# First attention: order of rows, maxima and keys in the odd slots, and of the prologue

## The edit

The normalised rows are made by `scalar_tensor_tensor` with the scale broadcast as a second tensor, first in the odd slots. In the odd slots TensorE transposes them ahead of the last keys, computes the next maxima ahead of the values, and turns its own output last. Of the eight key tasks of a group, 2, 5, 1 and 0 stand in its four slots where 2, 4, 1 and 1 stood. In the prologue, key tasks 2 and 3 are rotated wholly on VectorE, the keys' weights are split earlier, part of the first context is loaded later, and the numbers of `idle_products` change. The core of the diff:

```diff
-    KEYS, LATE_KEYS = {0: range(4, 8), 1: range(8, 11), 2: range(12, 14), 3: range(14, 16)}, {1: range(11, 12)}
+    KEYS, LATE_KEYS = {0: range(4, 8), 1: range(8, 11), 2: range(14, 16)}, {1: range(11, 14)}
     for q in range(1, B // 4 - 1):
         n = 8 + 8 * q
-        KEYS[4 * q], KEYS[4 * q + 1], LATE_KEYS[4 * q + 1] = range(n, n + 2), range(n + 2, n + 5), range(n + 5, n + 6)
-        KEYS[4 * q + 2], KEYS[4 * q + 3] = range(n + 6, n + 7), range(n + 7, n + 8)
+        KEYS[4 * q], KEYS[4 * q + 1], LATE_KEYS[4 * q + 1] = range(n, n + 2), range(n + 2, n + 5), range(n + 5, n + 7)
+        KEYS[4 * q + 2] = range(n + 7, n + 8)
...
-    MADE = (1, 2, 3)
+    MADE, WHOLE = (1,), (2, 3)
...
 # SyncE
-        load_context(0)
+        load_context(0, (0,))
...
-        load_context(1)
-        load_mask(1)
+        load_mask(1)
+        load_context(0, (1,))
+        load_context(1)
...
 # VectorE: normalised_rows
+            steps.link(nc.vector.scalar_tensor_tensor(scale[:], kept[p % 2][:], -1.0, rstd[p % 2][:], ALU.is_ge, ALU.mult))
             for j in range(2):
-                steps.did(nc.vector.tensor_scalar(scale[:, j:j + 1], kept[p % 2][:, j:j + 1], -1.0, rstd[p % 2][:, j:j + 1],
-                                                  ALU.is_ge, ALU.mult))
-            steps.wait()
-            for j in range(2):
-                last = nc.vector.tensor_scalar(xhat[:, j, :], x[:, 2 * p + j, :], mv[p % 2][:, j, 0:1], scale[:, j:j + 1],
-                                               ALU.subtract, ALU.mult)
+                last = nc.vector.scalar_tensor_tensor(xhat[:, j, :], x[:, 2 * p + j, :], mv[p % 2][:, j, 0:1],
+                                                      scale[:, j:j + 1].broadcast_to([S, D]), ALU.subtract, ALU.mult)
...
+        def whole_keys(n):
+            ...
+            steps.did(nc.vector.tensor_tensor(flat4(spare), flat4(bank[:, 0:QK]), rope[:, 3:4, 0:KL].broadcast_to(shape), ALU.mult))
+            steps.link(nc.vector.tensor_tensor(flat4(bank[:, 0:QK]), flat4(bank[:, 0:QK]), rope[:, 2:3, 0:KL].broadcast_to(shape),
+                                               ALU.mult))
+            steps.link(nc.vector.stream_shuffle(turned_keys, spare, mask=[lane ^ 1 for lane in range(32)]))
+            nc.vector.tensor_tensor(out, view(bank[:, 0:QK]), view(turned_keys), ALU.subtract).then_inc(
+                a_free[TASK[name][0]], 1)
...
 # VectorE: prologue
-        for n in range(4):
-            (first_keys if n in MADE else rope_keys)(n)
+        rope_keys(0)
+        first_keys(1)
+        whole_keys(2)
+        whole_keys(3)
         masks(1, 1)
         normalised_rows(1)
+        dve.wait_ge(keys_split, 1)
+        nc.vector.tensor_tensor(wk_lo[:], wk[:], wk_hi[:].bitcast(F32), ALU.subtract).then_inc(keys_split, 1)
         maxima(0, 0, 0)
         split_turned(("C",))
         split_turned(("X", 1))
-        dve.wait_ge(keys_split, 1)
-        nc.vector.tensor_tensor(wk_lo[:], wk[:], wk_hi[:].bitcast(F32), ALU.subtract).then_inc(keys_split, 1)
...
 # VectorE: odd slot
-                for n in keys_in(b)[:2]:
-                    rope_keys(n)
                 if more_pre(p):
                     masks(p + 2, P)
+                    normalised_rows(p + 2)
+                for n in ahead:
+                    rope_keys(n)
                 residual(b - 1)
-                for n in keys_in(b)[2:]:
+                if more_pre(p) and ahead:
+                    split_turned(("X", p + 2))
+                for n in behind:
                     rope_keys(n)
...
+                if more:
+                    maxima(b + 1, 1 - P, 0)
+                if more_pre(p) and not ahead:
+                    split_turned(("X", p + 2))
                 normalise(b)
...
-                if more:
-                    maxima(b + 1, 1 - P, 0)
...
-                if more_pre(p):
-                    normalised_rows(p + 2)
                 for n in late_keys(b):
                     rope_keys(n)
-                if more_pre(p):
-                    split_turned(("X", p + 2))
...
 # ScalarE: prologue
+        nc.scalar.copy(wk_hi[:], wk[:]).then_inc(keys_split, 1)
         cast_keys(0)
         transposed(("C",))
         transposed(("X", 1))
         fold_in(0)
-        nc.scalar.copy(wk_hi[:], wk[:]).then_inc(keys_split, 1)
...
 # TensorE: prologue
-        idle_products(40)
+        idle_products(44)
...
-        idle_products(10)
+        idle_products(22)
         score_maxima(0, 0, 0)
         transposes(("C",))
         transposes(("X", 1))
+        idle_products(6)
         turn_maxima(0, 0, 0)
-        pe.wait_ge(keys_split, 2)
...
 # TensorE: even slot
                 all_scores(b, P, j)
+                if first:
+                    pe.wait_ge(keys_split, 2)
                 project_queries(p + 1, (0, 1))
...
                 project_queries(p + 1, (2,))
                 score_maxima(b + 1, P, 1)
+                for n in even_keys(b)[:-1]:
+                    project_keys(n)
                 project_queries(p + 1, (3,))
...
-                for n in keys_in(b):
+                for n in even_keys(b)[-1:]:
                     project_keys(n)
...
 # TensorE: odd slot
-                few = len(keys_in(b)) < 2 and u is not None
+                ahead, behind = odd_keys(b)
                 all_scores(b, P, j)
                 turn_out(b - 1)
-                for n in keys_in(b)[:2]:
+                for n in ahead:
                     project_keys(n)
-                if few:
+                if u is not None and not ahead:
                     project_values(u, 0)
                 out_projection(b - 1)
-                for n in keys_in(b)[2:]:
+                if more_pre(p):
+                    transposes(("X", p + 2))
+                for n in behind:
                     project_keys(n)
+                score_maxima(b + 1, 1 - P, 0)
                 for r in range(3):
                     values(b, P, j, r)
-                if u is not None and not few:
-                    project_values(u, 0)
-                score_maxima(b + 1, 1 - P, 0)
+                turn_maxima(b + 1, 1 - P, 0)
                 if u is not None:
+                    if ahead:
+                        project_values(u, 0)
                     project_values(u, 1)
-                turn_out(b)
-                turn_maxima(b + 1, 1 - P, 0)
                 for n in late_keys(b):
                     project_keys(n)
-                if more_pre(p):
-                    transposes(("X", p + 2))
+                turn_out(b)
```

More of the change, by code:

```diff
@@ L518, in pa_tasks @@
             if b % 2 == 0:
-                yield from queries[:2] + tasks(front_keys(b)) + queries[2:] + values + tasks(keys_in(b))
+                yield from (queries[:2] + tasks(middle_keys(b)) + queries[2:3] + tasks(even_keys(b)[:-1]) + queries[3:] + values
+                            + tasks(even_keys(b)[-1:]))
+                continue
+            ahead, behind = odd_keys(b)
+            rows = [("X", p + 2)] if p + 2 < PAIRS else []
+            if ahead:
+                yield from tasks(ahead) + rows + tasks(behind) + values + tasks(late_keys(b))
             else:
-                yield from tasks(keys_in(b)) + values + tasks(late_keys(b)) + ([("X", p + 2)] if p + 2 < PAIRS else [])
+                yield from values[:1] + rows + values[1:]
     TASK, count = {}, [0, 0]
@@ L528, in layer0_attention, with keys_roped @@
     HI = {name: i + 1 for i, name in enumerate(name for name in TASK if name[0] in "XC")}
-    MADE = (1, 2, 3)
+    MADE, WHOLE = (1,), (2, 3)
+    def keys_roped(n):
+        return n if n <= 2 else max(2, n - 2)
     def empty(engine, name):
@@ L642, in load_mask, with load_context @@
             sp.dma_start(mask_in[p % 2][:], t["mask0"][2 * p:2 * p + 2].rearrange("b s k -> s b k")).then_inc(masks_in[p % 2], 16)
-        def load_context(c):
+        def load_context(c, parts=(0, 1)):
             rows = t["ctx"].rearrange("b k d -> (b k) d")
-            sp.dma_start(ctx_in[c % 2][:, 0:2, :], rows[QK * c:QK * c + 256].rearrange("(i r) d -> r i d", r=128)).then_inc(
-                contexts_in[c % 2], 16)
-            sp.dma_start(ctx_in[c % 2][0:QK - 256, 2, :], rows[QK * c + 256:QK * c + QK]).then_inc(contexts_in[c % 2], 16)
+            if 0 in parts:
+                sp.dma_start(ctx_in[c % 2][:, 0:2, :], rows[QK * c:QK * c + 256].rearrange("(i r) d -> r i d", r=128)).then_inc(
+                    contexts_in[c % 2], 16)
+            if 1 in parts:
+                sp.dma_start(ctx_in[c % 2][0:QK - 256, 2, :], rows[QK * c + 256:QK * c + QK]).then_inc(
+                    contexts_in[c % 2] if c > 0 else context_end_in, 16)
         def place_values(u):
@@ L743, in gpsimd @@
         for n in range(4):
-            rope_keys(n)
+            if n not in WHOLE:
+                rope_keys(n)
         def slot(b, p, P, j, more):
@@ L752, in slot @@
                     rope_turn(p + 1, 1 - P, 1)
-                for n in front_keys(b):
```

(57 more changed lines are left out.)

10 lines of the change are left out of this document (6 added, 4 removed).

## The computation

```python
# q = layernorm(x), k = v = ctx_1024; 16 heads of 64; mask [32, 128, 77]
Q = (q @ Wq).reshape(b, ql, 16, 64)
K = (k @ Wk).reshape(b, kl, 16, 64)
V = (v @ Wv).reshape(b, kl, 16, 64)
Q, K = rope(Q), rope(K)
attn = einsum('bqhd,bkhd->bhqk', Q / 8, K)
attn = where(mask[:, None, :, :] == 0, -1e9, attn)
attn = softmax(attn, axis=-1)
x = x + einsum('bhqk,bkhd->bqhd', attn, V).reshape(b, ql, 1024) @ Wo
# then x += ffn0(layernorm(x)); x += attention1(layernorm(x), ctx); x += ffn1(layernorm(x))
```

## The kernel as it stood

| | us |
|---|---|
| median of 3 runs (lowest, highest) | 728.15 (726.73, 728.23) |
| the profiled execution's own time | 727.17 |
| its span | 725.3 |
| TensorE busy | 681.5 (94%) |
| VectorE busy | 531.1 (73%) |
| ScalarE busy | 387.0 (53%) |
| GpSimd busy | 433.1 (60%) |
| TensorE's waits, 60 to 410 us: for normalised rows | 3.9 in 7 |
| the same stretch: scores for a bank of shuffled keys | 2.5 in 4 |
| the same stretch: maxima for cast keys | 0.9 in 1 |
| before 60 us: maxima for cast keys | 3.7 in 1 |
| before 60 us: scores for the keys' low half | 2.6 in 1 |

### Profiler output for the unedited kernel

One profiled execution on the slowest core, in us unless ns is written; L12 is line 12 of the kernel. 1 busy time (PEld: TensorE's weight loads), 2 busy tenths in 40 slices (PEclk: granted clock), 3 DMA queues, 4 the chain that ended last, 5 costly groups with the idle time before them and its releaser, 6 DMA issues.

```text
span 725.3 us, 23490 instructions
## 1 busy us (share of the span) xinstructions
PE 681.5 (94%) x9246; PEld 570.5 (79%) x9251; DVE 531.1 (73%) x1649; ACT 387.0 (53%) x846; POOL 433.1 (60%) x560
## 2 busy tenths in 40 slices
PE   8699999999999999999999989999999999998775
PEld 6488788888888888888889868788888888875444
DVE  5666676767667678567677645777888878877996
ACT  2325345444453533544435453566666766766896
POOL 3567856766586586496488333456565555632675
PEclk9889999999999999999999999999999999999999
DMA  9401012011011101101101020000000000000011
GB/s 266 125 11 58 2 38 61 7 36 45 17 45 45 35 3 45 36 26 36 36 6 31 31 78 7 7 11 7 11 6 4 9 4 4 4 1 2 24 44 51
DMA packets 26767, 23.82 MB, mean 33 GB/s; under 512 B 7149, under 2 KB 23357, under 8 KB 26681
## 3 DMA queue, kind: packets, MB, share of 16 engines
q1 hardware_dynamic: 25864, 22.25, 10.9%
q10 hardware_dynamic: 816, 0.36, 0.2%
HBM read 10.25 MB, written 2.10 MB: 17 GB/s over the span
## 4 chain that ended last, share of the span: by engine, by line
PE 75%; DVE 13%; POOL 5%; issue 3%; ACT 3%; DMA 1%; SPq 0%; ACTq 0%; DVEq 0%
PE bank L1261 7%; PE bank L1219 7%; PE bank L1241 7%; PE bank L1883 6%; PE bank L1117 5%; PE bank L1223 4%; PE bank L1916 4%; PE bank L1118 4%; PE bank L1119 4%; PE bank L1252 3%; PE bank L1901 2%; DVE a_am L873 2%; DVE f_h_max L2133 2%; PE bank L1168 2%; PE bank L1857 1%
## 5 line engine op out<-in xcount | busy, mean ns | idle before, releaser
L722 POOL TENSOR_TENSOR a_turned<-a_turned,a_rope 128x512 f32<-128x512 f32 x63 | 81.8, 1298 | 50.1 <-DVE a_turned L826 50.1
L723 POOL TENSOR_TENSOR a_qr<-a_straight,a_turned 128x512 f32<-128x512 f32 x64 | 81.5, 1273 | 4.9
L1002 ACT CAST a_qb<-a_qr 128x512 bf16<-128x512 f32 x64 | 40.0, 624 | 69.2 <-POOL a_qr L723 69.2
L823 DVE TENSOR_TENSOR a_straight<-bank,a_rope 128x512 f32<-128x512 f32 x63 | 43.2, 685 | 34.5 <-PE bank L1119 33.4
L1219 PE MATMUL bank<-a_qr,a_kr 64*77 64x128 f32 x960 | 62.2, 278 | 5.1 <-DVE a_wk_lo L918 2.6
L1241 PE MATMUL bank<-a_vs,a_probs 77*64 77x65 f32 x2048 | 66.8, 223 | 0.0
L1241 PEld LDWEIGHTS bank<-a_vs,a_probs 77*64 77x64 f32 x2048 | 62.4, 137 | 4.5 <-issue 1.3
L734 POOL TENSOR_TENSOR a_k_turned<-a_k_turned,a_rope 128x308 f32<-128x308 f32 x61 | 47.9, 786 | 25.9 <-DVE a_k_turned L836 25.9
L1261 PE MATMUL bank<-a_wo,a_oTn 128*128 128x128 f32 x512 | 62.7, 276 | 0.6 <-ACT a_oTn L1027 0.6
L1219 PEld LDWEIGHTS bank<-a_qr,a_kr 64*77 64x77 f32 x960 | 54.3, 148 | 10.2 <-issue 7.4
L1261 PEld LDWEIGHTS bank<-a_wo,a_oTn 128*128 128x128 f32 x512 | 60.4, 192 | 1.5 <-ACT a_oTn L1027 0.8
(11 more groups left out here) (274 smaller groups left out, 1945.1 us busy)
## 6 DMA issues: line engine op xcount, KB each, us to landing
a_vs<-a_stage SPq DMA_DIRECT2D x16, 312.8 KB
out<-x_all SPq DMA_DIRECT2D x16, 128.0 KB, 1.8
x_all<-in_x_dram SPq DMA_DIRECT2D x7, 256.0 KB, 5.8
a_vs<-a_stage SPq DMA_DIRECT2D x4, 308.8 KB
a_mask_in<-in_mask SPq DMA_DIRECT2D x16, 77.0 KB, 5.6
a_wv<-in_ctx SPq DMA_DIRECT2D x16, 77.0 KB
a_ctx_in<-in_ctx SPq DMA_DIRECT2D x8, 128.0 KB
a_vs<-a_stage SPq DMA_DIRECT2D x4, 211.2 KB
```

Source lines behind the costliest of these rows:

```text
L722: steps.link(nc.gpsimd.tensor_tensor(tv, tv, rope[:, 1:2, :].broadcast_to([128, 4, S]), ALU.mult))
L723: nc.gpsimd.tensor_tensor(qr[P][:, 2 * k:2 * k + 2, :, :].rearrange("p t j s -> p (t j) s"), sv, tv, ALU.subtract if made else ALU.add).th ...
```

## Forecast, written ahead of the run

TensorE was taken to bound the first attention, so only its idle time and the prologue's slow clock could pay: 728.15 - 5.5 (prologue) - 1 (later slots) = 721.6 us, range 716.5 to 726.5.

## On the chip

The edit saved 1.2% of the run time.

The changed kernel takes 719.52 us against 728.19 us before, 8.7 us less; the ratio is 0.9878 with a 95% interval of 0.9847 to 0.9908. One of its four executions, with a mean granted clock of 0.654, took 917.95 us and is left out of that ratio; the other three took 719.26 to 719.62. The profiled execution took 719.26 us, its span is 716.7 us.

What follows compares the result with a forecast made beforehand.

Steps and rivals of the forecast that it cites:

- 5.5 us for the prologue: Prologue: net gain of 5.5 us from earlier first scores and full clock, after what slot 0 gives back.
- The split of the key weights: Prologue: scores wait for the low half, made last, 33.81 to 35.05 us; making it before the first maxima ends that.
- The two keys on VectorE: Prologue: moving two of four key tasks from GpSimd to VectorE ends the wait for keys about 1.7 us sooner.
- The clock: Prologue, 30 to 40 us: longer filler brings full clock, 1.8 us back on 32 score products, about 0.7 on fold products.
- the start of the first scores: Prologue: turned maxima near 31.3 us after VectorE's rows, low half and maxima, scores right behind, 3.7 us earlier.
- What slot 0 gives back: Slot 0: some gain lost as VectorE turns keys more slowly than TensorE projects them; 0.7 us by the sums.
- The later slots: Slots after the prologue: 3.9 us and 1 us of waits gone, 4 us of new waiting, net gain 1 us.
- The wait of the rows: Later slots: the 0.55 us wait of the row transposes goes in seven slots, 3.9 us.
- the normalised output is late: Slots without keys: maxima and row split delay normalising on VectorE, TensorE waits 0.6 us in seven slots, 4 us lost.
- the 2.5 us in which the scores waited for a bank: Later slots: some of the key waits go, counted as 1 us gained.
- The way to the other side: TensorE waits 0.6 us in 15 odd slots, prologue clock falls, leaving 3 us gain: 729.3 us; slower given 0.07.

Runs made afterwards that it cites:

- slot 29's exchange: Maxima put ahead of the next layer's first statistics on VectorE in slot 29; with the changed prologue, on the kernel before: 720.18 us against 727.28.

## Afterwards

### Why the kernel became 8.7 us faster, and where the forecast of 6.5 us was off

**The main cause is the prologue, 7.3 us**, measured with the prologue's part of the change alone (720.81 us against 728.11, interval 4.8 to 9.0); the new slots alone gave 1.7 us (726.40). The traces bear it out: with the prologue alone the value products of slot 0 start 7.57 us sooner than before, and those of slot 28 still 7.55. I had forecast 5.5 us for the prologue and 1 us for the slots; the direction and the main path were right, the prologue's sum was too small.

**The split of the key weights.** I argued that the first scores waited for the low half, made last, and that all of that wait was exposed. Right: with only this split moved ahead of the maxima the scores started 2.8 us sooner (32.31 in place of 35.09 us), and the kernel took 3.5 us less.

**The two keys on VectorE.** I expected the keys to be ready 1.7 us sooner. Right: with these two keys put back on GpSimd and all else changed, the first keys were cast at 27.95 us in place of 26.16, and the scores started at 31.78 in place of 30.00 us, 1.8 us later.

**The clock.** I expected the 32 score products to fall from 3.70 to 1.91 us and the 16 fold products behind them by 0.7. Right: 1.91 and 1.02 us, at a granted clock of 1.00 where it was 0.50 from 30 to 40 us, that is 2.4 GHz and 1.2. What TensorE did before shows in its idle time ahead of the first maxima: 3.73 us before, none in the changed kernel. With the filler products of before it idled for 1.32 us there and 0.59 us behind the maxima, the profiled clock fell to 0.84 from 30 to 40 us, and the scores took 3.48 us; without the two keys on VectorE it idled for 2.43 us, the profiled execution kept the full clock, and the other six were 1.7 to 3.8 us slower than it. The Trainium skill ("TensorE: Matmul & The Clock Gate", "What's actually happening") treats this clock as something that an idle engine loses; the traces agree in kind. But the gaps ahead of the first maxima do not settle it, and the new prologue does not secure the clock: with the new prologue and slot 29's exchange, one profiled execution had no such gap and scores at 1.97 us, and its clock still fell to 0.50 from 38 to 40 us, behind gaps of 0.80 and 0.36 us that the changed kernel has too. That cost 1.4 us by slot 0's value products.

**The step that was mis-sized: the start of the first scores.** I placed it at about 31.3 us by lining up VectorE's work; it came at 30.0. Two things make up the 1.3 us. The first is a term that I left out: with the end of the first context loaded later, the first cast of the query weights began at 8.05 in place of 8.75 us, and the chain behind it moved with it, so that the first keys were cast 2.3 us sooner and not 1.7. The nine kernels with the new load order had this cast at 7.80 to 8.23 us, and four of the five with the old order at 8.63 to 8.95; the fifth had 7.86, so 0.7 us is typical and not certain, and no run moved this load alone. The second is that VectorE's line of work cost nothing: I had let rows and low half delay the maxima, but the low half was ready at 27.9 us, and VectorE then still idled 0.18 us for TensorE's maxima products (28.11 us).

**What slot 0 gives back, forecast as 0.7 us** (3.7 + 1.8 + 0.7 - 5.5). I allowed for VectorE turning the first keys too slowly. Wrong: with the prologue alone nothing was given back. The lead was 7.57 us at slot 0's first projection (32.78 in place of 40.35 us) and 7.57 us at its value products. In the changed kernel it was 7.55 and 6.78 us, but only because the new order has 0.7 us of key products ahead of the value products there. These two terms, 1.3 and 0.7 us, are nearly all that the forecast of 5.5 us lacks to the 7.6 us seen in the trace.

**The later slots, forecast as 1 us net.** The slots alone gave 1.7 us, but not by the terms that I had added up: in the traces the new slots are worth nothing as far as slot 28, where the changed kernel leads by 7.37 us and the prologue alone by 7.55. The forecast's 1 us was near for another reason, and that is luck. The wait of the rows (3.9 us in seven slots) went, as said, and it is worth that when it goes alone: with masks and rows moved to the head of VectorE's odd slots and nothing else changed, the kernel of before took 723.38 us against 727.28, and its slot 28 began 5.5 us sooner. The rest of the change in the slots gave this back; its parts (TensorE's order, the distribution of the keys, VectorE's order that follows them) were not timed one by one. In the changed kernel the normalised output is late by 1.4 us in 6 slots, which I had priced at 4 us in 7, and the 2.5 us in which the scores waited for a bank are gone, of which I had counted 1; but TensorE also waits 2.0 us for a bank ahead of the row transposes, 1.3 us for the maxima and 1.1 us for banks ahead of key projections, none of which I had foreseen. Putting VectorE's normalising ahead of its row split in the changed kernel won 2.2 us (716.39 us, 10.9 less than the kernel before in the same group of runs).

**Slot 29, not in the forecast.** Here the new slots pay. A wait of 1.7 us for the turned maxima, behind the next layer's first statistics on VectorE, disappeared with the new order, and between slots 28 and 30 the changed kernel gained 1.2 us. Moving only these statistics behind the maxima in the kernel of before gave 2.2 us in the median (interval 0.9 to 3.7) and 0.9 us in the trace. The wait may cost more than its length. In the two kernels that kept it and came to it early, the one with the early rows alone and the one with the new prologue alone, the granted clock from 420 to 430 us was 0.83, and between slots 28 and 30 their leads shrank from 5.53 to 4.37 and from 7.55 to 6.43 us. The kernel before kept the wait too and stayed at 1.00 from 410 to 450 us, so that the wait brings the clock down is not shown.

**The way to the other side.** I feared 0.6 us of waiting for VectorE in each of 15 odd slots and a clock that falls again. Neither came in the changed kernel: the waits from 60 to 410 us sum to 6.7 us against 7.3, and the clock was 1.00 from 30 to 40 us.

What stays open: which part of the slots' change gave back what the early rows won; where 1.6 us of the early rows' 5.5 come from, as only 3.9 us of waits went; and what more than 0.9 us the move of the statistics gives.

The version that beats both kernels has the new prologue, the statistics behind the maxima and the early rows, with TensorE's order in the slots, the rows' operation and the distribution of keys as before: 714.15 us against 727.28, 13.1 us less.

### What to carry to other kernels

When a change bundles a producer moved early with a consumer moved early, time each alone: here the early producer gained 3.9 us in one engine's program, and the changes around it, the busiest engine's order among them, gave all of it back by slot 28. Time a kernel against its predecessor in the same group of runs: the kernel before moved by 0.9 us between groups, enough to make 2.2 us look like 3.1. When a lead is read off at one instruction, make sure that both kernels have done the same work by then. In a prologue, count each idle gap of TensorE twice, once for the wait and once for the products behind it, which may run at half clock, and follow the first load that the chain hangs on. Before moving work on VectorE, look at what GpSimd does at the new place.

### What the runs showed of the hardware

The normalised rows, 128x128 from SBUF to SBUF (the on-chip memory), took 344 ns each (339 to 347) at the end of the odd slots, where GpSimd was idle, and 1050 ns in the mean (836 at least, 1459 at most) at their head, beside GpSimd's rotation of queries and keys. Timeline of the kernel before, at the end of slot 7, with GpSimd idle for 7.81 us:

```profile
145.37 0.60 DVE L797 TENSOR_SCALAR a_xhat<-x_all,a_mv,a_scale 128x128 f32<-128x128 f32 x2
...
148.71 0.71 POOL L710 TENSOR_TENSOR a_rstd<-a_var,minus_half 128x2 f32<-128x2 f32 x1 [7.81 <-DVE a_var L787]
```

Timeline of the changed kernel in slot 9:

```profile
153.98 1.28 POOL L741 TENSOR_TENSOR a_turned<-a_turned,a_rope 128x512 f32<-128x512 f32 x1
...
155.32 2.24 DVE L819 SCALAR_TENSOR_TENSOR a_xhat<-x_all,a_mv,a_scale 128x128 f32<-128x128 f32 x2
155.34 1.28 POOL L742 TENSOR_TENSOR a_qr<-a_straight,a_turned 128x512 f32<-128x512 f32 x1
...
157.48 0.47 DVE L855 TENSOR_TENSOR a_k_straight<-bank,a_rope 128x308 f32<-128x308 f32 x1
...
158.52 0.41 PE L1164 MATMUL bank<-ident,a_xhat 128*128 128x128 f32 x2 [0.68 <-DVE a_k_turned L858]
```

The two rows need 2.24 us in place of 0.61, the keys on VectorE start only when they are done, and TensorE waits 0.68 us for a bank that holds a key. That is how the stretched rows reach the engine that sets the time. VectorE alone pays: GpSimd's operations kept their means (1281 and 1275 ns against 1282 and 1273), and VectorE's operations that read a bank did too (683 ns against 685). The one-tensor form at the same place took 1006 ns, the two-tensor form 1050.

The Trainium skill has a rule that bears on this in "SBUF — State Buffer", section "Who interferes with whom": a VectorE instruction with two SBUF inputs contends with a GpSimd instruction that reads SBUF, and in VectorE's 2-port mode whoever issues first gets a shared pair of ports for the whole instruction while the other is blocked. The traces agree for VectorE, which was stretched; that GpSimd is ever the one blocked is not seen here. By the part on two inputs alone the one-tensor form would have stayed near 344 ns; it went to 1006, which fits the part on the 2-port mode, though no run shows which mode it ran in.
